# A graph-attention kernel whose edge labels are packed four units to a word, with one of four compares made by ScalarE

**Profile.** How to read it: one execution, slowest core, us unless ns; L and a number is a source line. 1 busy time by engine, 2 the same in 40 slices (tenths; PEclk the granted TensorE clock), 3 DMA queues, 4 the chain that set the end, 5 groups by cost and what they waited for, 6 DMA issues and landing times.

```text
span 2058.2 us, 49018 instructions
## 1 busy us (share of the span) xinstructions
PE 2009.7 (98%) x17872; PEld 1780.0 (86%) x17872; DVE 1375.6 (67%) x3150; ACT 975.7 (47%) x910; POOL 93.9 (5%) x205
## 2 busy tenths in 40 slices
PE   7599999999999999999999999999999999999999
PEld 3488888888888888888888888888888899999998
DVE  5988777787777877778776366556664444445453
ACT  0577777777777777777774000000002333333332
POOL 0000100001000010000101000000000000000000
PEclk8799999999999999999999999999999999999999
DMA  9399999999999999999996545444540000000000
GB/s 337 123 321 336 332 335 337 332 334 338 330 339 334 327 338 332 340 330 336 335 332 234 155 144 157 151 145 146 161 145 26 19 18 18 18 18 18 18 17 17
DMA packets 163789, 433.39 MB, mean 211 GB/s; under 512 B 11888, under 2 KB 110384, under 8 KB 130960
## 3 DMA queue, kind: packets, MB, share of 16 engines
q1 hardware_dynamic: 163440, 432.19, 62.3%
q0 software_dynamic: 144, 0.20, 0.1%
q10 hardware_dynamic: 144, 0.10, 0.0%
HBM read 356.85 MB, written 75.50 MB: 210 GB/s over the span
## 4 chain that ended last, share of the span: by engine, by line
PE 96%; DVE 3%; DMA 1%; issue 0%; ACT 0%; SPq 0%; ACTq 0%; DVEq 0%
PE bank L867 44%; PE bank L925 22%; PE bank L941 22%; PE bank L852 5%; PE bank L826 1%; PE bank L901 1%; DVE z_region L537 1%; DVE misc L531 1%; DMA misc<-f_region 0%; DVE misc L545 0%; DMA z_region<-in_in2T 0%; DVE misc L554 0%; PE bank L838 0%; DVE f_region L744 0%; DVE misc L713 0%
## 5 line engine op out<-in xcount | busy, mean ns | idle before, releaser
L867 PE MATMUL bank<-z_region,misc 128*128 128x258 f16 x8192 | 962.0, 274 | 0.0
L867 PEld LDWEIGHTS bank<-z_region,misc 128*128 128x128 fp8e4 x8192 | 802.9, 98 | 113.6
L371 ACT ACTIVATE misc<-stage_region 128x2048 uint8<-128x2048 f32 x256 | 487.6, 1905 | 37.0 <-DMA adj<-misc 33.5
L941 PE MATMUL bank<-stage_region,f_region 128*128 128x256 f16 x4096 | 458.9, 273 | 0.0
L925 PE MATMUL bank<-y_region,f_region 128*128 128x256 f16 x4096 | 447.6, 273 | 2.3 <-DVE misc L713 2.3
L925 PEld LDWEIGHTS bank<-y_region,f_region 128*128 128x128 fp8e4 x4096 | 400.7, 98 | 48.9 <-issue 2.5
L941 PEld LDWEIGHTS bank<-stage_region,f_region 128*128 128x128 fp8e4 x4096 | 401.7, 98 | 46.5
L378 ACT ACTIVATE misc<-bank 128x1024 uint16<-128x1024 uint16 x256 | 261.9, 1024 | 245.0 <-PE bank L852 244.8
L545 DVE TENSOR_SCALAR misc<-f_region,nf 128x2048 uint8<-128x2048 f32 x256 | 326.7, 1276 | 0.0
L562 DVE TENSOR_SCALAR misc<-misc 128x512 uint32<-128x512 uint32 x256 | 110.0, 430 | 196.6 <-PE bank L867 194.6
L852 PE MATMUL bank<-identf,misc 128*128 128x128 f32 x1024 | 154.3, 273 | 23.0 <-DVE misc L554 23.0
(11 more groups left out here) (93 smaller groups left out, 855.9 us busy)
## 6 DMA issues: line engine op xcount, KB each, us to landing
stage_region<-in_adj SPq DMA_DIRECT2D x256, 1024.0 KB, 8.4
adj<-misc SPq DMA_DIRECT2D x128, 512.0 KB, 9.4
f_region<-adj SPq DMA_DIRECT2D x64, 1024.0 KB, 5.4
z_region<-in_in2T SPq DMA_DIRECT2D x8, 1024.0 KB, 14.6
y_region<-in_x SPq DMA_DIRECT2D x4, 1024.0 KB, 18.2
xt<-in_x SPq DMA_DIRECT2D x64, 64.0 KB, 7.3
x_d<-x SPq DMA_DIRECT2D x64, 64.0 KB, 7.6
xt<-x_d SPq DMA_DIRECT2D x64, 64.0 KB, 1.7
```

Of the source, the lines that this page charges most:

```text
L371: act.activation(a8[:, at, :], stage[:, at, :], ACT.Copy, scale=float(EDGE_BITS)).then_inc(a8_ready, 1)
L867: last = pe.matmul(acc(par, m), m_8[:, m, k % 2, i // HL, :, i % HL], z[:, t, m, :], start=(t == 0), stop=(t == T - 1))
L941: last = pe.matmul(bank[4 + s][:, 0:2 * C], slab[:, r, t // HL, :, t % HL], z2[:, t, :], start=(t == 0), stop=(t == T - 1))
```

**Starting point.**

- time, median of 3 (lowest to highest): 2059.98 us (2058.82 to 2060.45)
- the profiled execution: time, span: 2059.97 us, 2058.2 us
- busy: TensorE, VectorE, ScalarE: 2009.7, 1375.6, 975.7 us
- HBM read, written: 356.85 MB, 75.50 MB
- chain that ended last: PE 96%; L867 44%, L925 22%, L941 22%, L852 5%

**Computes.**

```python
# layer 0: attention over the edges, with rank-one logits
f1, f2 = in_fts @ w2 + b2, in_fts @ w3 + b3      # in_fts = inlayer2 @ W1.T
logits = adj * (f1[:, None] + f2[None, :])
coefs = softmax(leaky_relu(logits, 0.01) - 1e9 * (1 - (adj > 0)), axis=1)
x = layernorm(x + coefs @ x)
# layer 1: spectral diffusion with adj as the eigenvectors
x_spec = adj.T @ (x * mass[:, None])
x = layernorm(x + adj @ (exp(-evals * time) * x_spec))
```

**Patch.** All four units of a row block get their labels in one array of words: every byte holds four fields of two bits, one field for each unit, `01` or `10` by the sign. VectorE compares units 0 and 1 in one instruction and unit 2 in another, shifts and merges them; ScalarE makes unit 3's sign as a saturated int8, of which a mask keeps the top two bits. ScalarE scales the adjacency of unit k by 3 << 2k, and VectorE ors the four. One label instruction and four transposes then serve the whole block, one row block ahead of its products. What is stored is the packed adjacency, 2048 bytes per row instead of 8192; stage two cuts its pieces out of it on VectorE and joins the two halves for stage three. ScalarE also takes the sums out of PSUM and writes the normalised row, which VectorE did.

```diff
-            def edge_bytes(ib, k, fresh=False):
...
-                act.activation(a8[:, at, :], stage[:, at, :], ACT.Copy, scale=float(EDGE_BITS)).then_inc(a8_ready, 1)
+            def edge_bytes(r, k):
+                act.wait_ge(adj_loaded[k], 16 * r + 16)
+                if k == 3:
+                    act.wait_ge(a_merged, AM * r + 1)
+                elif k == 1:
+                    act.wait_ge(l_ready, r)
+                    act.wait_ge(aq_stored, 16 * r)
+                else:
+                    act.wait_ge(a_merged, AM * r)
+                act.activation(a[:, SLOT[k], :], stage[:, k, :], ACT.Copy, scale=float(3 << 2 * k)
+                               ).then_inc(a_ready, 1)
+            def signs(r):
...
+                act.activation(s8, f2row[:, 3 * UW:], ACT.Identity, bias=f1_huge[:, bass.ds(r, 1)], scale=HUGE
+                               ).then_inc(signs_ready, 1)
+            def sums_out(ib, par, first=False):
...
+                for k, (m, f, h) in enumerate(((0, row_pos, 0), (1, row_neg, 0), (0, row_pos, 1), (1, row_neg, 1))):
+                    last = act.activation(parts[:, k, :], acc(par, m)[:, h * ZL:(h + 1) * ZL], ACT.Copy,
+                                          scale=f[:, h, one])
+                last.then_inc(evicted, 1)
+            def row_block(ib, par, last, first, reuse):                      # ScalarE
+                sums_out(ib - 1, 1 - par, first)
+                for k in (0, 2):
+                    if last < 1:
+                        edge_bytes(ib + 2, k)
+                if last < 2:
+                    bank_out(ib + 1, 1 - par)
+                if last < 1:
+                    edge_bytes(ib + 2, 1)
+                    signs(ib + 2)
+                deviation(ib - 1)
+                if last < 1:
+                    edge_bytes(ib + 2, 3)
+                normalised(ib - 1, 1 - par, reuse)
...
-                dve.tensor_scalar(c8[:, at % 2, :], f2row[:, at * UW:(at + 1) * UW], nf1[:, bass.ds(row, 1)], 63.0,
-                                  ALU.is_gt, ALU.add).then_inc(c8_ready, 1)
...
-                dve.tensor_tensor(l8_w[:, at % 2, :], a8_w[:, at, :], c8_w[:, at % 2, :], ALU.bitwise_and
-                                  ).then_inc(l8_ready, 1)
...
-                dve.tensor_scalar(m_w[:, 0, at % 2, :], lt_w[:, at % 2, :], POS_BIT, None, ALU.bitwise_and)
...
+            def compare(r, j, fresh=False):
...
+                w = UW if j else 2 * UW
+                dve.tensor_scalar(c[:, 0:w], f2row[:, 2 * j * UW:2 * j * UW + w], nf1[:, bass.ds(r, 1)], 1.0,
+                                  ALU.is_gt, ALU.add).then_inc(c_step, 1)
+            def merge_c(r, j, fresh=False):
...
+                one, shift, other = (c_w[:, 0, :], 4, t_w) if j else (c_w[:, 1, :], 2, c_w[:, 0, :])
+                dve.scalar_tensor_tensor(t_w, one, shift, other, ALU.logical_shift_left, ALU.bitwise_or
+                                         ).then_inc(c_step, 1)
+            def merge_all_c(r):
...
+                dve.scalar_tensor_tensor(t_w, s_w, TOP_BITS, t_w, ALU.bitwise_and, ALU.bitwise_or
+                                         ).then_inc(c_step, 1)
+            def merge_a(r, j):
...
+                dve.tensor_tensor(a_w[:, 2 * j, :], a_w[:, 2 * j, :], a_w[:, 1, :], ALU.bitwise_or
+                                  ).then_inc(a_merged, 1)
+            def merge_all_a(r):
...
+                dve.tensor_tensor(a_w[:, 1, :], a_w[:, 0, :], a_w[:, 2, :], ALU.bitwise_or).then_inc(a_merged, 1)
+            def label(r, fresh=False):
...
+                dve.tensor_tensor(l_w, t_w, a_w[:, 1, :], ALU.bitwise_and).then_inc(l_ready, 1)
+            def bit_to_sign(dst, src, bit):
+                if bit <= 6:
+                    return dve.tensor_scalar(dst, src, 6 - bit, BIT, ALU.logical_shift_left, ALU.bitwise_and)
+                return dve.tensor_scalar(dst, src, bit - 6, BIT, ALU.logical_shift_right, ALU.bitwise_and)
...
+                pos, neg = (2 * k, 2 * k + 1) if k == 3 else (2 * k + 1, 2 * k)
+                bit_to_sign(m_w[:, 0, k % 2, :], lt_w[:, par, :], pos)
+                bit_to_sign(m_w[:, 1, k % 2, :], lt_w[:, par, :], neg).then_inc(masks_ready, 1)
...
+            def row_block(ib, par, last, first=False):                       # VectorE, inner blocks
+                masks(ib, 1, par)
+                    merge_a(ib + 1, 1)
+                    merge_c(ib + 1, 1)
+                    merge_all_a(ib + 1)
+                fin_of(0)
+                    merge_all_c(ib + 1)
+                fin_of(1)
+                masks(ib, 2, par)
+                fin_of(2)
+                    label(ib + 1)
+                fin_of(3, 4, 5)
+                masks(ib, 3, par)
+                fin_of(6)
+                    compare(ib + 2, 0)
+                fin_of(7)
+                    merge_c(ib + 2, 0)
+                    fin_of(8)
+                    merge_a(ib + 2, 0)
+                    masks(ib + 1, 0, 1 - par)
+                    compare(ib + 2, 1)
+                fin_of(9, 10)
+            def piece(n, k):                                                 # stage two
...
+                bit_to_sign(piece_w[:, k % RING], src, 2 * (n % (G // 2)) + 1).then_inc(piece_ready, 1)
+            def join_halves(k):
...
+                dve.tensor_scalar(dst, dst, EVEN_BITS, None, ALU.bitwise_and).then_inc(halves_step, 1)
...
+                dve.scalar_tensor_tensor(dst, other_w[k % 2], ODD_BITS, dst, ALU.bitwise_and, ALU.bitwise_or
+                                         ).then_inc(halves_step, 1)
...
             def row_block(ib, par, last, reuse):                             # TensorE
                 for k in range(U):
-                    if not (last and k + 2 >= U):
-                        transposes(ib, k + 2)
+                    if k == 2 and not last:
+                        transposes(ib + 1, 1 - par)
                     products(ib, k, par, False, reuse)
...
-            load_adj(0, 0)
-            load_x(0)
-            load_adj(0, 1)
-            for k in range(1, XP):
+            for k in range(XP):
                 load_x(k)
-            for k in range(2, U):
+            sp.wait_ge(fT_loaded, 32)
+            for k in CONV:
                 load_adj(0, k)
```

More of the change, by code:

```diff
@@ L35, in build @@
     SLOPE = 0.01
[L36 to L40, removed]
+    BIT, BIT_F8 = 0x40404040, 2.0
+    TOP_BITS = 0xC0C0C0C0
+    HUGE, SMALL = 2.0 ** 100, 2.0 ** 10
+    EVEN_BITS, ODD_BITS = 0x55555555, 0xAAAAAAAA
+    CONV = (0, 2, 1, 3)
+    SLOT = (0, 1, 2, 1)
     G = NB
@@ L140, in build @@
         bank = [ctx.enter_context(nc.psum_tensor(f"bank{k}", [P, 512], fp32)) for k in range(8)]
-        tp_u16 = [bank[4 + k][:, :].bitcast(u16) for k in range(4)]
+        tp_u16 = [bank[4 + k][:, :].bitcast(u16) for k in range(2)]
         f_bank = [bank[k][:, :] for k in (0, 2, 3)]
@@ L252, in _ @@
             row_block(T - 2, 0, False, False)
-            row_block(T - 1, 1, True, False)
+            for k in range(U):
+                sp.wait_ge(a_ready, U * (T - 1) + k + 1)
+            for k in range(RING):
+                sp.wait_ge(aq_stored, 16 * (k + 1) * PI)
+                sp.dma_start(early_b[:, k * PI:(k + 1) * PI, :], aq_half[0, :, k * PI:(k + 1) * PI, :]
+                             ).then_inc(early_loaded[k], 16)
+            sp.wait_ge(a_merged, AM * T)
+            sp.dma_start(aq_d[T - 1], a[:, 1, :]).then_inc(aq_stored, 16)
@@ L268, in _ @@
[L268 to L281, removed]
+            sp.wait_ge(multiplied, UN)
@@ new lines, in _, with load_bits, load_other @@
+            sp.wait_ge(aq_stored, 16 * T)
+            def load_bits(k):
+                sp.dma_start(bits_b[:, k * PI:(k + 1) * PI, :], aq_half[0, :, k * PI:(k + 1) * PI, :]
+                             ).then_inc(bits_loaded[k], 16)
+            def load_other(k):
+                sp.dma_start(other_b[k % 2], aq_half[1, :, k * PI:(k + 1) * PI, :]).then_inc(other_loaded[k % 2], 16)
+            for k in range(RING, NPC):
+                load_bits(k)
+            for k in range(RING):
+                load_bits(k)
@@ L283, in _ @@
+            for par in range(2):
+                store_x1(T - 2 + par, par)
+            sp.wait_ge(masks_ready, UN)
+            for k in range(2):
+                load_other(k)
+            for k in range(2, NPC):
+                sp.wait_ge(halves_step, 2 * (k - 1))
+                load_other(k)
             for h in range(2):
@@ new lines, in edge_bytes_first @@
+            def edge_bytes_first(k):
+                act.wait_ge(adj_loaded[k], 16)
+                if k == 3:
+                    act.wait_ge(a_merged, 1)
+                act.activation(a[:, SLOT[k], :], stage[:, k, :], ACT.Copy, scale=float(3 << 2 * k)
+                               ).then_inc(a_ready, 1)
+            def signs(r):
+                if isinstance(r, int) and r == 0:
+                    act.wait_ge(f2_marked, 1)
+                else:
```

(283 more changed lines are left out.)

313 lines of the change are left out of this document (148 added, 165 removed).

**After the run.** Change in run time: -3.2%.

The changed kernel takes 1994.26 us (median of 4, 1993.56 to 1995.11) against 2059.43 us before: a ratio of 0.9683, 95% interval 0.9666 to 0.9700, so 65 us less.

The account below looks back on a forecast made before the run. TensorE was taken to set the row loop's pace, with VectorE and ScalarE staying under it. 2060 - 82 (transposes) + 5 (start) + 3 (waits) gave 1986 us, range 1972 to 2018.

Parts of the forecast that it names:

- Blocks of 14.76 us, 82 us less: Row loop: without 12 of 16 transposes TensorE's block takes 14.32 + 0.44 = 14.76 us, 82 us less over 63 blocks.
- VectorE stays under TensorE, near 13 us: Row loop: VectorE's durations sum to 14.4 us per block but overlap, so near 13 us busy, under TensorE's 14.76.
- The prediction's count: Row loop, VectorE per block: compares 3.6 us, merges and labels 4.8, masks 3.4, finishing 2.6; 14.4 us in all.
- ScalarE, put at about 12.2 us per block: Row loop: ScalarE has five passes of 1905 ns and small ones, about 12.2 us per block.
- The smaller stores relieve the transfers: Row loop: stores shrink to a quarter, relieving transfers at a share of 0.98; no time of its own in the sum.
- 5 us lost at the start: Start: a whole row labelled before the first product, and more labelling among the table steps, lose an estimated 5 us.
- 3 us for waits: Row loop: a small wait per block may cost some more; 3 us in the sum.
- The rival: Row loop: label-to-mask chain doesn't overlap, blocks take about 16.8 us, 2110 us in all; slower given 0.06.

**Why the prediction was right in the row loop and short at the start.**

**Main cause.** The gain is twelve of sixteen label transposes per block that TensorE, which is busy all the time in the row loop, no longer makes. They cost 0.109 us each, 1.30 us of a block's 16.06. Taken out of the old kernel, with nothing else changed (the labels of three quarters of the columns go stale), they gave 82.6 us (1977.33 us); put back into the new one as twelve idle transposes per block they took 83.0 us (2077.29 us, one run). The packed labels are a way to need fewer transposes, and of those 82 us they keep 65.

**Blocks of 14.76 us, 82 us less: right.** The prediction took the products' time from a run of 96 products without transposes, and gave the rest of the block to the transposes. Both came out: 14.32 + 0.44 us by the chain, 81.6 us less over blocks 1 to 63.

**VectorE stays under TensorE, near 13 us: right.** It was busy for 438.49 of 500 us, 12.9 us per block. The step that carried this was to compare busy time with the sum of durations: before the change the single durations added up to 14.7 us per block, the busy time to 12.8. The margin was larger than it looked: with the fourth compare back on VectorE it worked for 13.9 us per block and the kernel took 1993.68 us, no different from 1994.26. So ScalarE's int8 signs have no part in the gain. Whether VectorE could also have kept the sums and the normalised row, which the change gives to ScalarE, was not tried. The prediction's count had a slip: three times 1276 ns for the compares is 3.8 us and not 3.6. It cost nothing, as the two compares took 2.35 and 1.28 us, and VectorE's durations added up to 14.6 us per block where 14.4 were counted. ScalarE, put at about 12.2 us per block, was busy for 11.9.

**The smaller stores relieve the transfers: true and worth nothing.** The stores fell from 8192 to 2048 bytes per row, the DMA share from 0.98 to 0.87. But the old kernel with a quarter of the transposes moved 364 GB/s, at a share of 1.00, and kept TensorE full; with a quarter of the stores as well it took 1979.35 us. A busy share of 0.98 at 334 GB/s was no wall. The Trainium skill, "Perfetto Trace Analysis", section "Identifying the Most-Contended Engine", advises HBM utilization over occupancy for DMA, because 16 engines make occupancy misleading; this trace agrees, as the share could rise by 0.02 only while the rate rose by 9%.

**5 us lost at the start: mis-sized, it was 13.2.** Block 0's products end at 123.6 us instead of 110.4. The prediction saw that a whole row must be labelled first, and that more labelling stands among the table steps, but put a small figure on it without adding up VectorE's steps. Ahead of the last table step VectorE now makes the labels of blocks 0 and 1 and the first part of block 2's; before, it compared and labelled single units, each just ahead of its products, and had got to the first units of block 1. The windows from 48.2 us to the end of the last table step, before and after (us, busy time and instructions of PE, PEld, DVE, ACT and POOL, clock, DMA share, GB/s):

```profile
48.20:104.40 56.20, 33.23 (x228) 29.33 (x228) 53.21 (x65) 33.92 (x32) 0.00 (x0) 0.74 0.36 115
48.20:119.90 71.70, 32.02 (x202) 25.48 (x201) 61.11 (x68) 42.98 (x32) 0.00 (x0) 0.69 0.51 187
```

The tables are complete 15.5 us later: VectorE has 7.9 us more work (53.2 to 61.1 us), of which merges and labels are 6.9 (4.1 to 11.0), and it is idle for 10.6 us instead of 3.0. Before, no product of block 0 waited for the last table step; now the last 16 do, and TensorE is idle for 5.1 us just before them. The idle time of VectorE is the part that a sum of work misses; the trace names it (engine and line that waited, what for, us, times, longest):

```profile
DVE misc L646 <- ACT misc L396: 6.4, 2, 3.5
DVE z_region L618 <- ACT z_region L383: 3.2, 1, 3.2
```

A merge of adjacency (L646) stands in program order among the table steps (L618) and waits for ScalarE's adjacency pass (L396), which stands behind ScalarE's own table passes (L383). With the compares, merges and label of block 1 and the first ones of block 2 cut to one word each, the kernel took 1984.41 us: that labelling is worth 9.9 us of the loss. The other 3 to 4 us of the later start were not tried one by one, and their cause stays open; the order of the first loads changed as well.

**3 us for waits: the size was near by luck, the place was not.** The prediction meant a small wait in every block, and the row loop has none: TensorE is busy for 500 of 500 us. What came instead is 1.7 us before stage two and 1.6 us within it. The timeline of the changed kernel shows what the first product of stage two (L1084) followed (start, us, engine and line):

```profile
1048.07 4.63 DVE L663 TENSOR_SCALAR f_region<-stage_region 128x2048 uint32<-128x2048 uint32 x4
1052.61 0.15 DVE L710 RECIPROCAL col<-sd 128x1 f32<-128x1 f32 x1
...
1053.00 0.49 ACT L441 ACTIVATE x<-tt,col 128x128 f32<-128x128 f32 x1 [4.52 <-DVE col L713]
...
1054.70 0.43 POOL L353 TENSOR_TENSOR y_region<-ym,y_region 128x128 f32 x1 [0.18 <-POOL y_region L351]
...
1055.22 4.96 PE L1084 MATMUL bank<-y_region,f_region 128*128 128x256 f16 x44 [1.72 <-issue]
```

The pieces that VectorE now cuts (L663 here) were not what it waited for: the first four were ready at 1052.70 us, before the last product of stage one ended at 1053.51. In the code the first product also waits for the rows y of every block but the last, and GpSimd (L353) finished the last of these at 1055.13, 0.09 us before the product began. VectorE cuts the four pieces in the middle of that block's normalisation, and ScalarE (L441) waited 4.5 us for the rest of it. Before, GpSimd had these rows at 1119.07 us, ahead of the end of stage one at 1121.87. With the twelve idle transposes per block the gap was 1.3 us, and the product again came 0.1 us behind GpSimd (1137.26 and 1137.37 us). Cutting the pieces after the normalisation was not tried.

The 1.6 us within stage two are no cost that the change always has: it took 451.9 us here and 449.8 with the fourth compare back on VectorE, 450.3 in the old kernel and 451.7 in the old kernel with a quarter of the transposes and of the stores. In the execution shown TensorE sat idle for 2.1 us, and between 1283 and 1285 us the granted clock was 0.50 (1.2 GHz), with 11 products in these 2 us; in the old kernel the clock stayed at 1.00 (2.4 GHz) after an idle time of 2.3 us at the same step, with 19 products in 2 us. The run of the old kernel with the 451.7 us had such a fall too, to 0.55 after 2.0 us of idle time.

**The rival: did not come.** Blocks of 16.8 us were to follow if the chain from label over transposes, ScalarE's copy and merges to the next masks did not overlap. The labels are made a block ahead of their products, and the chain kept up: the mask steps waited for products (59.9 us in 500), not for labels, and VectorE was idle for 1.8 us of a block.

**What to carry to other kernels.**

When one engine is full, price a change by what leaves that engine and take the unit price from two stretches of the same chain, one with and one without the operation. Then check each other engine by its busy time per block (not by summed durations) against the new period; here work moved between engines that stay under it was worth nothing (VectorE at 12.9 or 13.9 us of 14.76), and so were saved bytes, as the rate could still rise. A longer pipeline pays its lead once at the start: add up the in-order steps ahead of the first full block, waits on other engines included, before giving it a number. At the seam to the next stage, look for work that an in-order engine does early inside a chain that somebody waits for.

**What the runs showed of the hardware that was not expected.**

The transfers reached 364 GB/s over 500 us, one core running, after 334 GB/s had looked like the end at a share of 0.98. The Trainium skill, "Perfetto Trace Analysis", section "Roofline", says that a single trn2 core can pull more than its share of 358 GB/s when it is alone, bounded by about 435 GB/s; the trace agrees with the first half, and no run here reached the bound.

VectorE's merges of two tensors take longer while GpSimd works. The timeline of the changed kernel shows merges of one line and size twice in one block, alone and beside GpSimd (start, us, engine and line):

```profile
503.80 0.68 DVE L635 SCALAR_TENSOR_TENSOR misc<-misc 128x512 uint32<-128x512 uint32 x1
...
509.37 0.65 POOL L353 TENSOR_TENSOR y_region<-ym,y_region 128x128 f32 x1 [0.18 <-POOL y_region L351]
509.66 0.91 DVE L635 SCALAR_TENSOR_TENSOR misc<-misc 128x512 uint32<-128x512 uint32 x1
```

It is 0.91 us instead of 0.68, and so in all 34 blocks of the stretch from 500 to 1000 us: 0.91 to 0.92 us for the merge that meets GpSimd, 0.67 to 0.68 for the other. TensorE never waits there, so it costs nothing here. The Trainium skill, "SBUF — State Buffer", section "SBUF: two separate sides", says that a VectorE operation with two SBUF inputs and a GpSimd operation that reads SBUF lock each other out of a shared port; the longer merge agrees with that, but no run took GpSimd's work away, so the cause is not shown.
